# A planned kernel is laid out anew: new orders for all engines, half of a weight load moved forward, and more matmuls that keep TensorE busy

### What does this kernel compute?

```python
x = L0_attn_q
x = x + _L0_attn_ref(_layernorm(x), W_query, W_key, W_val, W_out)
x = x + _L0_ffn_ref(_layernorm(x), Wr, br, W1, b1, W2, b2)
x = x + _L1_attn_ref(_layernorm(x), qkv_w, qkv_b, out_w, out_b)
x = x + _L1_ffn_ref(_layernorm(x), w_gate, w_up, w_down)
```

### What does the change do?

All tables have new numbers, so the units stand in another order on every engine and use other banks. Three things go beyond an order:

- `w2` is loaded in two halves: the first two pieces are issued before SP waits for the copies of `pack`, the others after them as before.
- The epsilon of every norm is added by VectorE right behind the statistics instead of by GpSimd ahead of the root. The `eps` tile and its memset are gone.
- `WARM_AT` has 65 entries instead of 30.

In the changed file the code's lines stand up to two numbers higher.

```diff
-    (0,): [1510, 1526, 1540, 1554, 1568, 1581, 1667, 1681, 1801, 1814, 1856, 1870, 1883, 1951, 2000, 2014, 2046, 2060, 2073, 2123,
...
+    (0,): [1591, 1607, 1621, 1635, 1648, 1698, 1712, 1725, 1820, 1834, 1901, 1978, 1992, 2006, 2099, 2131, 2149, 2163, 2212, 2244,
...
-WARM_AT = [38, 51, 64, 78, 91, 104, 117, 130, 144, 157, 170, 183, 196, 240, 326, 570, 1029, 4086, 4099, 4112, 4223, 4592, 5298, 5311,
-    5324, 5337, 5492, 5506, 5519, 5566]
...
+WARM_AT = [38, 47, 56, 66, 75, 84, 93, 102, 112, 121, 130, 139, 148, 158, 167, 176, 185, 194, 204, 213, 222, 261, 270, 346, 662, 671,
+    680, 732, 812, 934, 943, 987, 1109, 1227, 1284, 1294, 1303, 1531, 1540, 1549, 1559, 4163, 4173, 4182, 4251, 4551, 5145, 5154,
+    5248, 5307, 5316, 5384, 5393, 5499, 5508, 5517, 5526, 5535, 5545, 5554, 5563, 5572, 5581, 5616, 5625]
...
-        eps = sb("eps", [P, TC])
...
-            def load_weight(dst, w):
+            def load_weight(dst, w, pieces=range(LOADS)):
                 cols = NCH * P // LOADS
-                for n in range(LOADS):
+                for n in pieces:
                     load(dst[:, n * cols:(n + 1) * cols], t[w][:, n * cols:(n + 1) * cols], S[f"{w}_loaded"][n])
...
             load(second[:, :], t["second"], S["second_loaded"])
+            load_weight(w2, "w2", range(LOADS // 2))
             if (0, 1) not in PACKED_BY_PE:
                 pack_parts(0, 1)
-            load_weight(w2, "w2")
+            load_weight(w2, "w2", range(LOADS // 2, LOADS))
             load(third[:, :], t["third"], S["third_loaded"])
...
             def root(n, b):
 
-                pool.wait_ge(S["ln_step"][n], LN_STEPS * (b + 1))
-                g.tensor_tensor(var_eps[n][b][:, :], mean_var[n][b][:, :, 1], eps[:, :], ALU.add).then_inc(S["ln_var"][n], 1)
                 pool.wait_ge(S["ln_var"][n], b + 1)
...
                     v.bn_aggr(mean_var[n][b][:, c, :], stats[n][b][:, c, :]).then_inc(S["ln_step"][n], 1)
+                dve.wait_ge(S["ln_step"][n], LN_STEPS * (b + 1))
+                v.tensor_scalar(var_eps[n][b][:, :], mean_var[n][b][:, :, 1], EPS, None, ALU.add).then_inc(S["ln_var"][n], 1)
...
-            for tile_of, value in ((half_power, 0.5), (rsqrt_power, -0.5), (eps, EPS)):
+            for tile_of, value in ((half_power, 0.5), (rsqrt_power, -0.5)):
```

More of the change, by code:

```diff
@@ L69 @@
 SCORES_AT = {
[4 rows of a table removed]
[4 rows of a table added]
 }
 SCORE_BANKS = {
[4 rows of a table removed]
[4 rows of a table added]
 }
 EXPS_AT = {
[4 rows of a table removed]
[4 rows of a table added]
 }
 EXP_BANKS = {
[4 rows of a table removed]
[4 rows of a table added]
 }
 VALUES_AT = {
[L98 to L101, removed]
+    (0, 0): [759, 881, 1042, 1124],
+    (0, 1): [1375, 1442, 2279, 2314],
+    (1, 0): [4198, 4409, 4729, 4813],
+    (1, 1): [5004, 5085, 5186, 5269],
 }
 VALUE_BANKS = {
[L105 to L108, removed]
+    (0, 0): [6, 6, 6, 5],
@@ L109 @@
+    (0, 1): [7, 6, 5, 7],
+    (1, 0): [6, 4, 6, 6],
+    (1, 1): [7, 7, 6, 5],
 }
 HIDDEN_AT = {
[4 rows of a table removed]
[4 rows of a table added]
 }
 HIDDEN_BANKS = {
-    (0,): [7, 5, 4, 6, 7, 5, 5, 7, 7, 6, 7, 6, 5, 5, 6, 5, 4, 6, 5, 6, 7, 4, 6, 5, 4, 6, 4, 6, 4, 6, 7, 6],
-    (1,): [5, 7, 6, 5, 7, 6, 7, 5, 6, 5, 6, 7, 5, 6, 5, 7, 6, 4, 5, 7, 6, 7, 6, 7, 6, 7, 6, 4, 4, 7, 6, 5],
+    (0,): [4, 6, 7, 5, 4, 7, 5, 4, 7, 4, 4, 6, 4, 5, 5, 7, 5, 6, 5, 7, 4, 5, 6, 5, 7, 6, 5, 5, 4, 5, 4, 5],
+    (1,): [7, 4, 5, 7, 4, 5, 7, 5, 6, 7, 7, 6, 4, 7, 4, 5, 7, 5, 4, 7, 6, 4, 7, 4, 5, 4, 6, 7, 5, 7, 6, 4],
@@ L159 @@
+SINGLE_BANKS = {('P0x', 0): 7, ('P0qk', 0): 6, ('P0v', 0): 7, ('q00', 0): 5, ('q01', 0): 4, ('k00', 0): 7, ('q03', 0): 6,
[9 rows of a table added]
 MAXIMA_AT = {
[4 rows of a table removed]
[4 rows of a table added]
 }
 PROBS_AT = {
[4 rows of a table removed]
[4 rows of a table added]
 }
 HEADS_AT = {
-    (0, 0): [845, 949, 1021, 1129],
-    (0, 1): [1395, 1430, 2190, 2225],
-    (1, 0): [4179, 4388, 4697, 4804],
-    (1, 1): [5014, 5100, 5186, 5239],
+    (0, 0): [857, 926, 1116, 1169],
+    (0, 1): [1421, 1488, 2325, 2359],
+    (1, 0): [4243, 4458, 4790, 4858],
+    (1, 1): [5050, 5173, 5262, 5315],
 }
 RELUS_AT = {
[4 rows of a table removed]
[4 rows of a table added]
 }
@@ L187 @@
 GATINGS_AT = {
-    (0,): [1817, 1844, 1993, 2133, 2402, 2555, 2719, 2925],
-    (1,): [2990, 3113, 3350, 3519, 3741, 3798, 3939, 4066],
-}
-SCALAR_AT = {('P0x', 0): 248, ('P0qk', 0): 316, ('P0v', 0): 354, ('q00', 0): 380, ('k00', 0): 398, ('k03', 0): 413, ('k01', 0): 429,
[3 rows of a table removed]
-    ('rope_q', 0): 3265, ('rope_k', 0): 3283, ('GT', 1): 3601, ('P1x', 1): 4233, ('rope_q', 1): 4375, ('rope_k', 1): 4400,
[3 rows of a table removed]
-VECTOR_AT = {('places', 0, 0): 271, ('places', 0, 1): 277, ('places', 0, 2): 282, ('places', 0, 3): 288, ('places', 0, 4): 293,
[14 rows of a table removed]
@@ L217 @@
[L217 to L228 removed]
+    (0,): [1937, 1963, 2091, 2223, 2477, 2650, 2808, 3003],
+    (1,): [3176, 3203, 3406, 3574, 3762, 3855, 3996, 4137],
+}
@@ new lines @@
+SCALAR_AT = {('P0x', 0): 269, ('P0qk', 0): 336, ('P0v', 0): 357, ('q00', 0): 400, ('q01', 0): 412, ('k00', 0): 424, ('w1_hi', 0): 439,
[3 rows of a table added]
+    ('rope_q', 0): 3365, ('rope_k', 0): 3393, ('GT', 1): 3656, ('P1x', 1): 4307, ('rope_q', 1): 4445, ('rope_k', 1): 4471,
[3 rows of a table added]
+VECTOR_AT = {('places', 0, 0): 247, ('places', 0, 1): 288, ('places', 0, 2): 294, ('places', 0, 3): 299, ('places', 0, 4): 305,
[14 rows of a table added]
+STATS_AT = {('0', 0): 151, ('0', 1): 253, ('M', 0): 1384, ('M', 1): 2554, ('1', 0): 3030, ('1', 1): 4163, ('F', 0): 5274,
+    ('F', 1): 5506}
@@ L229 @@
+APPLY_AT = {
+    ('0', 0): [221, 236],
+    ('0', 1): [394, 409],
+    ('M', 0): [1488, 1503],
+    ('M', 1): [2624, 2672],
+    ('1', 0): [3099, 3114],
+    ('1', 1): [4259, 4274],
+    ('F', 0): [5343, 5359],
+    ('F', 1): [5576, 5591],
 }
 ENTMAX_AT = {
-    (0,): [1538, 1588, 1596, 1613, 1622, 1630, 1638, 1647, 1655, 1664, 1733, 1742, 1750, 1759, 1767, 1775, 1784, 1792, 1801],
-    (1,): [2681, 2690, 2698, 2715, 2742, 2750, 2759, 2767, 2775, 2784, 2854, 2862, 2870, 2879, 2887, 2896, 2904, 2912, 2921],
-}
@@ L250 @@
+WARM_BANKS = [0, 0, 0, 0, 0, 0, 0, 0, 0, 0, 0, 0, 0, 0, 0, 0, 0, 0, 0, 0, 0, 0, 0, 0, 6, 6, 6, 7, 7, 7, 7, 4, 4, 4, 4, 4, 4, 4, 4, 4,
+    4, 4, 4, 4, 4, 5, 2, 4, 2, 0, 0, 0, 0, 0, 0, 0, 0, 0, 0, 0, 0, 0, 0, 0, 0]
 PACKED_BY_PE = [(0, 0), (1, 1)]
```

26 lines of the change are left out of this document (8 added, 18 removed), and 158 rows, old and new, of tables (EXPS_AT, EXP_BANKS, HIDDEN_AT, MAXIMA_AT).

### What does the profiler show before the change?

One profiled execution on the slowest core, in us unless ns is written; L12 is line 12 of the kernel. 1 busy time (PEld: TensorE's weight loads), 2 busy tenths in 40 slices (PEclk: granted clock), 3 DMA queues, 4 the chain that ended last, 5 costly groups with the idle time before them and its releaser, 6 DMA issues.

```text
span 161.0 us, 3239 instructions; the slowest of 8 cores (156.4 to 161.0 us)
## 1 busy us (share of the span) xinstructions
PE 145.6 (90%) x1234; PEld 112.6 (70%) x1234; DVE 93.7 (58%) x241; ACT 86.8 (54%) x167; POOL 36.9 (23%) x50
## 2 busy tenths in 40 slices
PE   7888996993699999999989999999899999998893
PEld 2365653661599998899978999999467655455672
DVE  6749976882480711343555731952969998116792
ACT  3069888581153886245634283545548767671330
POOL 7854943305307000021344200000410000002200
PEclk9999999999557999999999999999999998589999
DMA  4893179990000000000000050000000000000002
GB/s 121 145 303 128 65 207 202 303 308 18 0 6 0 0 0 4 0 0 0 4 0 0 0 185 15 2 4 2 0 0 4 0 0 4 0 0 0 4 0 65
DMA packets 4350, 8.45 MB, mean 52 GB/s; under 512 B 368, under 2 KB 2672, under 8 KB 4336
## 3 DMA queue, kind: packets, MB, share of 16 engines
q1 hardware_dynamic: 4336, 8.25, 18.2%
HBM read 6.41 MB, written 0.26 MB: 41 GB/s over the span
## 4 chain that ended last, share of the span: by engine, by line
PE 58%; DVE 16%; DMA 9%; POOL 5%; SPq 3%; ACT 3%; issue 2%; POOLq 0%; DVEq 0%; ACTq 0%
PE pair L619 17%; DMA wd<-in_wd 8%; DVE top L943 7%; PE pair L591 6%; PE pair L603 5%; PE pair L604 4%; PE pair L607 4%; PE pair L569 4%; SPq L471 3%; PE pair L676 2%; POOL ent_t L845 2%; ACT probs L734 2%; PE pair L642 2%; PE pair L556 2%; PE pair L634 2%
## 5 line engine op out<-in xcount | busy, mean ns | idle before, releaser
L734 ACT ACTIVATE hidden<-pair,second 128x256 f32<-128x256 f32 x64 | 27.4, 474 | 29.6 <-PE pair L607 27.2
L943 DVE TENSOR_REDUCE top<-pair 128x4 f32<-128x1024 f32 x32 | 38.2, 1217 | 6.3 <-PE pair L556 6.1
L734 ACT ACTIVATE probs<-pair 128x1024 f32<-128x1024 f32 x32 | 32.2, 1024 | 7.9 <-PE pair L569 7.3
L619 PE MATMUL pair<-w,hidden 128*128 128x128 f32 x256 | 33.9, 281 | 1.0 <-DVE x L957 1.0
L619 PEld LDWEIGHTS pair<-w,hidden 128*128 128x128 f32 x256 | 31.7, 197 | 1.6 <-DVE x L957 1.2
L603 PE MATMUL pair<-xM_hi,w_hi 128*128 128x256 f32 x64 | 21.3, 333 | 0.0
L957 DVE SCALAR_TENSOR_TENSOR x<-pair,gates,x 128x128 f32<-128x128 f32 x32 | 9.7, 344 | 17.9 <-PE pair L619 17.6
L607 PE MATMUL pair<-xM_lo,w_hi 128*128 128x256 f32 x64 | 18.8, 294 | 0.0
L604 PE MATMUL pair<-xM_hi,w_lo 128*128 128x256 f32 x64 | 18.8, 294 | 0.0
L591 PE MATMUL pair<-probs,val 128*32 128x256 f32 x256 | 18.1, 409 | 0.4 <-ACT probs L734 0.3
L569 PE MATMUL pair<-pack 32*128 32x256 f32 x128 | 15.6, 340 | 1.3 <-ACT probs L734 0.8
(11 more groups left out here) (117 smaller groups left out, 177.5 us busy)
## 6 DMA issues: line engine op xcount, KB each, us to landing
w<-in_w SPq DMA_DIRECT2D x8, 512.0 KB, 8.7
pack<-qk_parts SPq DMA_DIRECT2D x6, 256.0 KB, 2.6
third<-in_third SPq DMA_DIRECT2D x1, 898.0 KB, 12.3
wgu<-in_wgu SPq DMA_DIRECT2D x1, 384.0 KB, 11.2
first<-in_first SPq DMA_DIRECT2D x1, 256.5 KB, 3.0
x<-in_x SPq DMA_DIRECT2D x2, 128.0 KB, 3.5
out<-x SPq DMA_DIRECT2D x2, 128.0 KB, 1.9
wd<-in_wd SPq DMA_DIRECT2D x1, 192.0 KB, 12.2
```

Source lines behind the costliest of these rows:

```text
L619: last = mm(banks[WORK_BANKS["result", b, e][0]][:, tile * P:(tile + 1) * P], hidden[:, (NCH * b + c) % RING, tile * P:(tile + 1) * P], w2 ...
L734: return nc.scalar.activation(dst, src, func, **kw)
L943: v.tensor_reduce(top[b][:, g, :, columns_of].rearrange("p c j -> p j c"), pair_banks("score", l, b, g, p), AX, ALU.max).then_inc(S["max_d ...
```

### What were the times without the change?

| | |
|---|---|
| timed, median of 2 (lowest, highest) | 164.67 us (164.4, 164.94) |
| the profiled execution's own time | 162.86 us |
| span of its slowest core (core 1); all cores | 161.0 us; 156.4 to 161.0 |
| mean granted TensorE clock, core 1; all cores | 0.947; 0.947 to 0.978 |
| busy on core 1: PE, PEld, DVE, ACT, POOL | 145.6, 112.6, 93.7, 86.8, 36.9 us |
| `keep_warm` matmuls on core 1 | 30, busy 10.6 us |
| moved by DMA | 8.45 MB, mean 52 GB/s |

### What did the forecast say?

Core 1's span bounded the kernel, with its chain of waits from `wd` to the transposes and falling clock. Sum: 3.3 + 2.7 + 1.0 - 0.9 = 6.1 us, 162.86 - 6.1 = 156.8 us; range 152.5 to 161.3.

### Faster or slower?

Faster: a run takes 6.7% less time than it did.

The changed kernel takes 153.32 us (median of 11, 152.71 to 153.56) where the kernel before takes 164.82 us (median of 10, 162.97 to 167.13): a ratio of 0.933, with a 95% interval of 0.930 to 0.937. The forecast was 156.8 us in a range of 152.5 to 161.3. So the sign and the range held, and the kernel came out 3.5 us faster than the sum said (3.8 in the profiled execution, 153.03). Two things have therefore to be explained: which of the parts gave what they were booked with, and where the rest comes from.

The account below looks back on a forecast made before the run.

Parts of the forecast that it names:

- Half of w2: Two loads ahead of the `pack` copies: `wd` lands at 34.6, batch 0's second-norm transposes at 38.2; 3.3 us gained.
- The clock at 40 us: With work in TensorE's gap, the stretch from the first expert product to 50.0 runs at full speed: 2.7 us gained.
- The gating of batch 0: The first product needing it, chunk 11, starts at about 51 us; the gating should be over at 49.
- Entmax of batch 1: Last expert's gating and next norm's statistics precede entmax's second half on VectorE: 1.0 us gained, 0 at the other end.
- Epsilon: Eight small VectorE operations replace eight on GpSimd: 0 in the sum, at most 0.5 us either way.
- Fillers: 35 more fillers, eight of them ahead of the first transposes: 0.9 us lost, with ends of 0 and 7.6.
- Layer 1's clock: Core 1's low clock from 136 us, for some 6.2 us, left as it is: up to 3.1 us to win.
- Layer 1 and the tail otherwise: The same work in another order in layer 1 and the tail: 0, a microsecond either way.
- the clock that falls all the same: Rival: it falls somewhere in the first 50 us, 2.7 us missing: 159.5, with the median's distance 161.3; chance 0.14.
- The copies of `pack` did not pay: Rival judged: copies late behind the half of w2 hold TensorE, costing at most 3.4 us: 160.2; chance 0.08.
- Fillers of 0.4 us each: Slower rival: fillers at the lower clock delay needed work; 22 on the path give 167.4, median 169.2; chance 0.05.
- That `wd` comes as late as before: Rival: another limit sets when `wd` lands, so 3.3 us are missing: 160.1; chance 0.05.

Follow-up runs that it names:

- The other removals: Two runs: the changed kernel without its ten layer 1 fillers (152.80 us), and without its eight fillers at slots 662 to 987 (152.71 us).
- `no_l1_fill`: The changed kernel without its ten fillers at slots 4163 to 5316 (layer 1); 152.80 us.
- `start10`: The changed kernel with 10 fillers instead of 21 ahead of the first transposes; 151.95 us, ratio 0.931 to the kernel before.

### Why was the prediction right, and which steps were off?

The sum had the right parts, but one term that was left at nothing, layer 1's falling clock, was worth 3.0 us, and the place of the transposes gave half of what was booked for it. The stages of the two profiled cores that the sum is about, core 1 before and core 0 after, show this; core 3 of the load move alone, which has no fall, tells how much of a stage's gain is clock. The expert stage ends with these rows, in the order of the columns:

```profile
110.51 1.95 PE L619 MATMUL pair<-w,hidden 128*128 128x128 f32 x16
104.09 1.95 PE L620 MATMUL pair<-w,hidden 128*128 128x128 f32 x16
104.83 1.60 PE L621 MATMUL pair<-w,hidden 128*128 128x128 f32 x12
```

| stage, us | before, core 1 | load move alone, core 3 | changed, core 0 |
|---|---|---|---|
| to the transposes `Mx` of batch 0 | 41.53 | 37.15 | 40.29 |
| from there to the first expert product | 2.63 | 1.77 | 1.71 |
| from there to the end of the last expert result | 68.30 | 67.12 | 64.43 |
| from there to the end of the span | 48.54 | 45.56 | 44.77 |

- **Half of w2, 3.3 us booked.** The mechanism held: conversions before 35.5 (33.48), and no wait of the root for a load. The size held in the order before (3.2 to 3.4 us at full clock). In the change the place of the transposes failed: 38.2 was right for the load alone (37.15 and 38.15 on its cores 3 and 0), but here they stand at 40.29 and 39.14. I took the statistics' time from the order before, at 35.99; here they are ready at 37.7, as the stage comes later, and the work that was moved ahead stands in front too. Undone in the changed order, the load move costs 0.6 us at full clock.
- **The clock at 40 us, 2.7 us booked.** The fall cost 2.0 us on core 1, where it lasts 10 us (2.63 + 68.30 against 1.77 + 67.12), and 0.7 to 1.35 on the cores where it lasts 7. At full clock the wait for batch 0's gating appears, 1.16 us in the order before and none in the changed one. Both together are 3.2.
- **The gating of batch 0.** The reasoning held, but narrowly: chunk 11 starts at 51.77 on core 0, forecast about 51, with no idle time before it, and VectorE's gating rows end at 51.58, forecast 49.
- **Entmax of batch 1, 1.0 us booked.** Held: 0.99 us with the load move alone, none at 76 to 88 in the changed kernel. With the wait above, that is 2.15 of the 2.7 us by which the expert stage is shorter than with the load move alone (67.12 to 64.43). No run explains the rest.
- **Epsilon, 0.** Held: 0.2 us between the medians, with intervals that overlap.
- **Fillers, -0.9 booked.** Too small: the start alone costs 1.6 us of mean span. The end of the 21 at 8.0 was nearly right (8.33), but I let later waits absorb part of the delay, and none does. With 13 fillers the transposes `Mx` stand at 38.1 to 38.9 us, where the forecast had them. The other removals (152.80 and 152.71 beside 153.03) show nothing that their intervals could tell from 0. The Trainium skill (TensorE: Matmul & The Clock Gate, The mechanism) has matmuls keep their order; by that rule each filler delays what stands behind it, and the trace agrees where the work behind was ready, at the start. In the tail it was not ready: ten fillers fit into a wait of 2.36 us.
- **Layer 1's clock, 0 booked.** This is the step that failed. The row of the fall was there, with "up to 3.1 us (half of it) to win" written beside it, and I left it at nothing because no filler stands in the middle of that stage. `no_l1_fill` shows that none is needed there, and the fall is gone from the profiled changed kernel. It was worth 3.0 us (48.54 against 45.56). I also treated the falls as belonging to places of one core, where in all 28 executions the slowest core had more than one, or a long one.
- **Layer 1 and the tail otherwise, 0.** The last stage is 0.8 us shorter than with the load move alone (45.56 to 44.77): inside the microsecond allowed.

Together, 161.0 to 151.2 is 9.8 us: 1.2 at the transposes, 2.0 for the fall at 40 us, 2.8 for the expert stage with the products ahead of it, 3.0 for the fall in layer 1 and 0.8 for the rest. Booked were 6.1. The missing 3.7 is layer 1's fall, 0.8 in the last stage and some 1.1 around the experts, less 1.2 at the transposes. So errors of both signs met in the sum, and the time lies inside the range in part by luck, but also because the range's lower end counted just this fall, with 3.1. Adding nothing for the median was right in its sign: the changed kernel's median lies only 0.3 us above its profiled execution.

Of the rivals, the clock that falls all the same is what the kernel does without its fillers; with them it shows in one of 16 executions. The copies of `pack` did not pay: in TensorE's timeline of core 0 from 15 to 42 us no row names one of them as what ended an idle time. Fillers of 0.4 us each are seen only at the start (ten in 4.45 us in `start10`; the ten of the tail take 2.35). That `wd` comes as late as before is refuted by the first row of GpSimd.

What stays open: why identical idle rows let one core fall and not another, what made two cores of the changed kernel fall once, and what keeps layer 1's clock up. The new order was never run without the other parts of the change, so its own share isn't shown either.

### What carries over to other kernels?

With a time that is the slowest of eight cores, price a falling clock from the spans and clocks of all cores in several executions, not from the one fall of one profile: here each microsecond at the lower clock cost 0.33 us on average, but a fall of some 7 us cost 0.7 to 1.35 us at one place and 3.0 at another, and the slowest core always had more than one fall or a long one. Fill waits of TensorE that are known to be waits, short ones too, but count the fillers ahead of the first real work against the moment at which that work is ready: 13 cost nothing to the clock there and 21 cost 1.6 us. When a load is late, move it first; it took three lines, gave 3.2 to 3.4 us at full clock in the order before and closed most of the gap that made the clock fall. In the changed order only 0.6 us of that was left to see, so price a part on the path that the whole change leaves.
